# A four-layer residual chain on one core: the order of splits, gathers, stores and loads at seven places between the stages, and a third buffer for the units' raw weights

### What does this kernel compute?

```python
# x: (32, 64, 1024) float32; four index vectors of 32 entries, one per batch row
x = x + einsum('bct,bcd->bdt', x, W0[cond])                       # condition layer, L0
def lora_add(base, inp, A, B):                                     # per-row adapter of rank 16
    t = einsum('bri,bni->bnr', A[0][lora], inp)
    return base + einsum('bor,bnr->bno', B[0][lora], t) * 0.5
gate = lora_add(einsum('bnh,fh->bnf', x, W_gate), x, A_gate, B_gate)   # F = 2752
up   = lora_add(einsum('bnh,fh->bnf', x, W_up),   x, A_up,   B_up)
act  = silu(gate) * up
x = x + lora_add(einsum('bnf,hf->bnh', act, W_down), act, A_down, B_down)
x = x + (causal long convolution of x with a generated kernel, + x*D) * (t < length)   # L2
x = x + einsum('bct,bcd->bdt', x, W3[subj]) + bias[subj]           # subject layer
```

### What does the change do?

Raw weights of the units: a third buffer is added, in the place of a down buffer, and the loads of the second pass and of the first frame's blocks are issued one step sooner. First down steps of the first pass: both halves of their split are moved, on ScalarE behind the fourth and fifth copy of the second condition layer, on VectorE behind the adapter's products. First frame of the first pass: TensorE's rest adapter goes behind Q7, and VectorE's weight sums behind the add into t5. GpSimd: the eight stores of the second half's input are tied to other down steps, the residual loads of the second pass start two steps later, and the first adapter's gather goes between the residual loads. SyncE: the 2 MB load of x1 moves from down step 50 to 60 of the second pass.

```diff
@@ -162,11 +162,12 @@
         (whl,), _ = place(top, [("whl", [P, 2, 2, KB, P], F32R)])
 
         (raw,), sum_base = place(raw_base, [("raw", [P, 4, KH, P], F32)])
-        (wraw,), _ = place(raw_base, [("wraw", [P, 2, KB, P], F32)])
+        (wraw0, wraw1), _ = place(raw_base, [("wraw0", [P, KB, P], F32), ("wraw1", [P, KB, P], F32)])
         (asum,), ev_base = place(sum_base, [("asum", [P, 3, KH, P], F32)])
 
         (u2, t5, u3, g0, g1), hl_base = place(ev_base, [(n, [P, TOK], F32) for n in "u2 t5 u3 g0 g1".split()])
-        (lr_raw,), _ = place(sum_base, [("lr_raw", [P, 8, P], F32)])
+        (lr_raw, wraw2), _ = place(sum_base, [("lr_raw", [P, 8, P], F32), ("wraw2", [P, KB, P], F32)])
+        wraw = (wraw0, wraw1, wraw2)
         (t32,), _ = place(hl_base - TOK * 4, [("t32", [P, TOK], F32)])
 
 
@@ -248,7 +249,7 @@
         x_hi = sem("x_hi")
         x_lo = sem("x_lo")
         silu_table = sem("silu_table")
-        w_in = [sem(f"w_in{i}") for i in range(2)]
+        w_in = [sem(f"w_in{i}") for i in range(3)]
         w_hi = sem("w_hi")
         w_lo = sem("w_lo")
         w_used = sem("w_used")
@@ -340,10 +341,10 @@
         UNIT_W = {"rest": 0, 0: 2, 1: 4, 2: 6, 3: 8}
 
 
-        UNIT_RAW = {"rest": 1, 0: 0, 1: 1, 2: 0, 3: 1}
+        UNIT_RAW = {"rest": 1, 0: 2, 1: 0, 2: 1, 3: 2}
         UNIT_HL = {"rest": 1, 0: 0, 1: 0, 2: 0, 3: 0}
 
-        RAW_PASS = (8, 9)
+        RAW_PASS = (4, 5, 8)
 
 
         T_STEPS = 3 * 4 + 4 * 2
@@ -414,7 +415,7 @@
         def unit_views(u, kh):
 
             ks = slice(kh * KH, kh * KH + KH)
-            r = wraw[:, UNIT_RAW[u], :, :].rearrange("p a b -> p (a b)").rearrange(
+            r = wraw[UNIT_RAW[u]][:, :, :].rearrange("p a b -> p (a b)").rearrange(
                 "p (b g k r) -> p g b k r", b=HB, g=2, r=RANK)
             h, l = (whl[:, UNIT_HL[u], i, ks, :].rearrange("p k (g b r) -> p g b k r", g=2, r=RANK)
                     for i in range(2))
@@ -423,7 +424,7 @@
         def rest_views(kh):
             ks = slice(kh * KH, kh * KH + KH)
             b = UNIT_HL["rest"]
-            return wraw[:, UNIT_RAW["rest"], ks, :], whl[:, b, 0, ks, :], whl[:, b, 1, ks, :]
+            return wraw[UNIT_RAW["rest"]][:, ks, :], whl[:, b, 0, ks, :], whl[:, b, 1, ks, :]
 
         def ad_views(j):
 
@@ -448,7 +449,7 @@
             def load_unit(p, u):
 
                 buf = UNIT_RAW[u]
-                dst = wraw[:, buf, :, :].rearrange("p a b -> p (a b)").rearrange("p (b w) -> p b w", b=HB)
+                dst = wraw[buf][:, :, :].rearrange("p a b -> p (a b)").rearrange("p (b w) -> p b w", b=HB)
                 for b in range(HB):
                     at = p * 2 * CB + u * HB + b
                     k = sp.value_load(ids[0:1, at:at + 1], min_val=0, max_val=NLORA - 1)
@@ -539,7 +540,7 @@
             def down_loads(p):
                 for s in range(ND):
                     load_down(p, s)
-                    if p and s == 50:
+                    if p and s == 60:
 
                         sp.wait_ge(d_ev, n_evd(1, 4, 1))
                         for i in range(4):
@@ -553,7 +554,7 @@
                 first_lo = p * W_PASS + 2
 
                 def load_rest():
-                    sp.dma_start(wraw[:, UNIT_RAW["rest"], :, :], wrest[:, :, :]).then_inc(w_in[1], 16)
+                    sp.dma_start(wraw[UNIT_RAW["rest"]][:, :, :], wrest[:, :, :]).then_inc(w_in[1], 16)
 
                 if p == 0:
                     load_x(0, range(2))
@@ -568,24 +569,32 @@
                 else:
                     sp.wait_ge(d_lo, n_lo(0, ND - 4))
                     load_rest()
+                    sp.wait_ge(d_lo, n_lo(0, ND - 3))
+                    load_unit(p, 0)
                     sp.wait_ge(d_lo, n_lo(0, ND - 1))
-                    load_unit(p, 0)
+                    load_unit(p, 1)
                 sp.wait_ge(w_lo, first_lo + UNIT_W["rest"])
-                load_unit(p, 1)
+                if p == 0:
+                    load_unit(p, 1)
+                else:
+                    load_unit(p, 2)
                 sp.wait_ge(w_lo, first_lo + UNIT_W[0])
-                load_unit(p, 2)
+                if p == 0:
+                    load_unit(p, 2)
+                else:
+                    load_unit(p, 3)
                 if p == 0:
                     sp.wait_ge(l0_copied, KH)
                     store_x0(0, 0)
                 sp.wait_ge(w_lo, first_lo + UNIT_W[1])
-                load_unit(p, 3)
+                if p == 0:
+                    load_unit(p, 3)
+                load_block(0, A11)
+                load_block(0, A21)
                 if p == 0:
                     sp.wait_ge(l0_copied, NQ)
                     store_x0(1, 1)
                 sp.wait_ge(w_lo, first_lo + UNIT_W[2])
-                load_block(0, A11)
-                load_block(0, A21)
-                sp.wait_ge(w_lo, first_lo + UNIT_W[3])
                 load_block(0, A12)
                 load_block(0, A22)
 
@@ -760,7 +769,10 @@
 
             def residual_in(p, at):
 
+
                 for i, (m, c) in enumerate(((0, 0), (1, 1), (0, 1), (1, 0))):
+                    if i == 2:
+                        load_adapt(p, 0)
                     for half in range(2):
                         pool.wait_ge(d_lo, n_lo(p, at + 2 * i))
                         lbs = slice(4 * m + 2 * half, 4 * m + 2 * half + 2)
@@ -770,7 +782,7 @@
             pool.wait_ge(l0_copied, NP * NQ)
             for c in range(2):
                 for i, lbs in enumerate(quarters):
-                    pool.wait_ge(d_lo, n_lo(0, 3 + 8 * c + 2 * i))
+                    pool.wait_ge(d_lo, n_lo(0, (1, 2, 4, 5, 7, 8, 20, 22)[4 * c + i]))
                     k = slice(2 * i % KH, 2 * i % KH + 2)
                     pool.dma_start(x0_dram[NP + c, :, lbs, :], xraw[:, i // 2, c, k, :]).then_inc(x0b_stored, 16)
             pool.wait_ge(x_sum, X_SUMS * NP)
@@ -778,7 +790,8 @@
             pool.wait_ge(x0_stored, 16 * 2)
             pool.wait_ge(x0b_stored, 16 * 8)
             residual_in(0, 24)
-            for i in range(3):
+            store_x1(0)
+            for i in range(1, 3):
                 load_adapt(0, i)
                 store_x1(i)
             load_adapt(0, 3)
@@ -817,8 +830,8 @@
             pool.wait_ge(kzero_ready, 1)
             pool.dma_start(k_dram[:, T:KROW], kzero[:, :]).then_inc(k_stored, 16)
 
-            residual_in(1, 21)
-            for i in range(3):
+            residual_in(1, 23)
+            for i in range(1, 3):
                 load_adapt(1, i)
             pool.wait_ge(kg, KG_K)
             pool.dma_start(k_dram[:, 0:T].rearrange("h (a j) -> a h j", j=LS),
@@ -873,7 +886,7 @@
 
             def unit_hi(p, u, kh):
                 buf = UNIT_RAW[u]
-                act.wait_ge(w_in[buf], 16 * (RAW_PASS[buf] * p + {"rest": 1, 0: 4, 1: 5, 2: 8, 3: 9}[u]))
+                act.wait_ge(w_in[buf], 16 * (RAW_PASS[buf] * p + {"rest": 1, 0: 4, 1: 4, 2: 5, 3: 8}[u]))
                 if u == "rest":
                     if p:
                         act.wait_ge(*step_done(0, ND - 3))
@@ -970,7 +983,7 @@
                     a_split(p, f + 1, Q2)
                     act.wait_ge(prod, n + USED_AT[Q3])
                     a_split(p, f + 1, Q3)
-                else:
+                elif p:
                     down_hi(p, 0)
                     down_hi(p, 1)
                 act.wait_ge(ev, n_ev(p, f) + 4)
@@ -1111,6 +1124,8 @@
                     act.wait_ge(ws_stored, 16 * LEFT)
                     for q in range(NQ):
                         l0_copy(1, q)
+                        if q in (3, 4):
+                            down_hi(0, q - 3)
                     down(0, {2: [lambda: form_hi(1, 0)], 5: [lambda: form_hi(1, 1)], 9: [lambda: form_hi(1, 2)],
                              11: [lambda: save_p1(0)], 14: [lambda: form_hi(1, 3)], 18: [lambda: form_hi(1, 4)],
                              24: [lambda: form_hi(1, 5)], 42: [form_last]})
@@ -1270,12 +1285,16 @@
                 if not zero:
                     pe.wait_ge(ev, e - 4)
                 product(p, f, Q5, BC, True).then_inc(prod, 1)
-                a_down(p, f - 1)
+                rest_late = zero and p == 0
+                if not rest_late:
+                    a_down(p, f - 1)
                 if zero:
                     pe.wait_ge(x_lo, p * NPROD + 6)
                 else:
                     pe.wait_ge(ev, e - 3)
                 product(p, f, Q7, BE, True).then_inc(prod, 1)
+                if rest_late:
+                    a_down(p, f - 1)
                 pe.wait_ge(p1_copied, n_f(p, f + 1, 1))
                 product(p, f, Q2, BA, False)
                 pe.wait_ge(lb_lo, n_f(p, f + 1, 1))
@@ -1862,13 +1881,16 @@
                 dve.wait_ge(p1_copied, n_f(p, f + 1, 1))
                 dve.wait_ge(prod, n + 2)
                 tt(u2[:, :], ps[:, BB, :], u2[:, :], ALU.add).then_inc(ev, 1)
-                if not last:
+                sums_first = p or not isinstance(f, int) or f > 0
```

(7 more changed lines are left out.)

### What did one profiled run look like?

The page is one execution under the profiler, slowest core; times in us unless marked ns, Lnnn a source line. Parts: engine busy times, 40 slices in busy tenths (PEclk is TensorE's granted clock), DMA queues, the critical chain, the costliest instruction groups (busy, mean ns, idle before and its releaser), DMA issues.

```text
span 1717.1 us, 27107 instructions
## 1 busy us (share of the span) xinstructions
PE 1656.9 (96%) x8664; PEld 1420.6 (83%) x8664; DVE 1266.4 (74%) x1801; ACT 709.3 (41%) x1075; POOL 460.5 (27%) x525
## 2 busy tenths in 40 slices
PE   6899999999998998999999999999999999989998
PEld 6778888888887877888888888888887787879997
DVE  4877778777874875765777777777758987658887
ACT  4433333333332543433333333333334633346656
POOL 6135654444442010002121222222211100443330
PEclk9999999999999999999999999999999999999999
DMA  8545655554556687775333333333327877667744
GB/s 242 192 149 162 187 177 158 167 158 161 161 162 239 224 280 269 243 268 174 111 119 106 117 119 104 113 119 107 116 94 234 270 245 242 230 244 244 239 167 196
DMA packets 148090, 313.73 MB, mean 183 GB/s; under 512 B 18243, under 2 KB 42979, under 8 KB 146755
## 3 DMA queue, kind: packets, MB, share of 16 engines
q1 hardware_dynamic: 110578, 218.17, 39.2%
q0 software_dynamic: 20176, 63.43, 11.6%
q10 hardware_dynamic: 17280, 31.46, 4.9%
HBM read 249.78 MB, written 69.50 MB: 186 GB/s over the span
## 4 chain that ended last, share of the span: by engine, by line
PE 73%; DVE 11%; DMA 6%; issue 4%; POOL 2%; ACT 2%; SPq 1%; another core or an unknown queue 1%; ACTq 0%; DVEq 0%; POOLq 0%
PE ps L1168 55%; PE ps L1437 5%; PE ps L1206 4%; PE ps L1434 3%; DVE dhl L1915 3%; DMA ysub<-act_dram 2%; DMA draw<-in_bd,row_d 1%; PE ps L1466 1%; POOL wbd L658 1%; PE ps L1247 1%; PE ps L1245 1%; DVE draw L1927 1%; DVE xop L1819 1%; PE ps L1450 1%; ACT dhl L855 1%
## 5 line engine op out<-in xcount | busy, mean ns | idle before, releaser
L1168 PE MATMUL ps<-xop,aop_a 128*128 128x512 f32 x2016 | 474.4, 391 | 0.8 <-DVE aop_a L1842 0.8
L1168 PEld LDWEIGHTS ps<-xop,aop_a 128*128 128x128 f32 x2016 | 373.9, 188 | 75.3 <-issue 1.0
L1168 PE MATMUL ps<-dhl 128*128 128x512 f32 x1680 | 390.4, 393 | 8.5 <-DVE dhl L1915 8.4
L1168 PEld LDWEIGHTS ps<-dhl 128*128 128x128 f32 x1680 | 315.8, 189 | 80.2 <-DVE dhl L1915 14.9
L1168 PE MATMUL ps<-xop,aop_b 128*128 128x512 f32 x1512 | 368.7, 393 | 4.9 <-issue 3.1
L1168 PEld LDWEIGHTS ps<-xop,aop_b 128*128 128x128 f32 x1512 | 280.6, 190 | 60.4 <-issue 5.3
L855 ACT ACTIVATE dhl<-draw 128x1024 fp32r<-128x1024 f32 x156 | 164.6, 1059 | 264.8 <-PE ps L1168 155.1
L1915 DVE TENSOR_TENSOR dhl<-draw,dhl 128x1024 fp32r<-128x1024 f32 x156 | 189.8, 1221 | 78.2 <-ACT dhl L855 76.1
L658 POOL DMA_INDIRECT lb_raw<-in_bgu,row_b x168 | 176.9, 1053 | 76.5 <-issue 38.7
L672 POOL TENSOR_SCALAR row_b<-row_b 128x4 int32<-128x4 int32 x40 | 22.6, 566 | 529.4 <-DVE lb_hl L1859 529.4
L1842 DVE TENSOR_TENSOR aop_b<-raw,aop_b 128x512 fp32r<-128x512 f32 x84 | 61.4, 731 | 81.1 <-ACT aop_b L855 80.9
(11 more groups left out here) (240 smaller groups left out, 2307.9 us busy)
## 6 DMA issues: line engine op xcount, KB each, us to landing
raw<-in_wgu SPq DMA_DIRECT2D x168, 256.0 KB
draw<-act_dram SPq DMA_DIRECT2D x140, 256.0 KB
rtoep<-k_dram SPq DMA_DIRECT2D x64, 512.0 KB, 4.4
draw<-ws_dram SPq DMA_DIRECT2D x80, 256.0 KB
draw<-in_wd SPq DMA_DIRECT2D x76, 256.0 KB
ysub<-act_dram SPq DMA_DIRECT2D x60, 256.0 KB
wsum<-in_wds SPq DMA_DIRECT2D x20, 512.0 KB
act_dram<-t ACTq DMA_DIRECT2D x40, 256.0 KB, 2.1
```

What stands on the lines that cost most here:

```text
L1168: ins = pe.matmul(bank, wt, r, start=start and k == 0 and n == 0, stop=stop and k == nk - 1 and n == 2, skip_group_check=True)
```

### How long did it take before?

| what | value |
|---|---|
| time, median of 3 runs | 1714.29 us (1710.01 to 1715.8) |
| profiled execution, its own time | 1718.79 us |
| its span in the profile | 1717.1 us |
| TensorE busy | 1656.9 us, 96% |
| VectorE busy | 1266.4 us, 74% |
| ScalarE busy | 709.3 us, 41% |
| GpSimd busy | 460.5 us, 27% |
| granted TensorE clock, mean | 0.986 of full speed |
| bytes moved by DMA | 313.73 MB, 183 GB/s over the span |

### What was expected?

TensorE, busy for 96% of the span, was taken as the bound, so only its idle time and slow-clock stretches could go. Terms of 26.6 us, less 3 to 4 for new waits, gave 1691 us, range 1681 to 1702.

### What happened to the run time?

The edit saved 1.8% of the run time.

The changed kernel took 1683.55 us (median of 4 runs, 1679.54 to 1686.19) against 1713.23 us before (4 runs, 1710.01 to 1715.8): a ratio of 0.9823, with a 95% interval of 0.9807 to 0.9839. That is 29.7 us less. The span of the profile after is 1678.1 us; TensorE is busy for 1639.8 us of it (98%), and its mean granted clock is 0.997.

The account below looks back on a forecast made before the run.

Parts of the forecast that it names:

- Splits out of the last frame: End of first frame loop: two down splits no longer precede the t5 add; gaps 3.64, 1.67 and slow clock 1.5 go, 6.9 us.
- Gather ahead of the last residual loads: Down stage's adapter: its gather no longer queues behind the last residual load; gap 5.55 and slow clock 1.5 go, 7.0 us.
- Load of x1 ten steps later: Second down stage: the 2 MB load leaves the stretch with the gap of 2.92; 4.4 us with the clock.
- Moved stores: Stores moved in a stretch where DMA is 86% busy: about 1.5 us gained.
- First frame: Rest's adapter behind Q7, sums behind t5 add: 3.4 of 5.2 us gaps gained; first bank's copy and u3 add end last.
- Third buffer: Units of second pass: loads start one step sooner; about 3.4 us of the 3.27 gap and slow matmuls behind it returns.
- New waits: Whole kernel: transfers squeezed into less time and new small waits take back 3 to 4 us.
- strongest way to the other side: Down steps 4 to 7: later loads queue among six stores, TensorE waits 4 us at six steps; about 1716 us; slower 0.02.

### Why was the prediction right, and where its sum was off?

The kernel became 29.7 us faster (1713.2 to 1683.6, ratio 0.9823, interval 0.9807 to 0.9839), because TensorE waits less at the borders of the stages, and no longer runs at its lower clock behind the gaps that went. Three of the edits carry most of it: put back alone, the order of two down splits cost 7.3 us, the place of one gather about 7.4, and that of a 2 MB load 6.6. Between a second profile of the kernel before and the one after, TensorE's idle time falls from 60.3 to 38.3 us, and its busy time from 1651.9 to 1639.8 us for the same 8664 matmuls.

Forecast were 23 us (1691 us, 1681 to 1702): six terms of together 26.6 us, less 3 to 4 for new waits. The stages say where the gain lies; both columns are one execution each, the one of before the second profile of it.

| stage | before, us | after, us | gain, us |
|---|---|---|---|
| first frame | 31.35 | 27.83 | 3.5 |
| end of the frame loop to the first down step | 24.27 | 15.80 | 8.5 |
| down steps 0 to the adapter of step 31 | 95.57 | 87.04 | 8.5 |
| that adapter's 16 matmuls | 3.78 | 2.08 | 1.7 |
| units of the second pass | 33.19 | 33.18 | 0.0 |
| second down stage | 240.36 | 232.12 | 8.2 |

The rows add up to 30.4 us, of the 34.1 by which these two spans differ; the rest are pieces of about 1 us in other stages, and the execution after was 4 us faster than its kernel's median.

**Splits out of the last frame, 6.9 us in the sum (its own parts, gaps of 3.64 and 1.67 and 1.5 for the clock, make 6.8).** Right, by mechanism and size. With these two splits alone put back the stretch from the second condition layer's first product to the first down step took 22.78 us and not 15.80, and the kernel 1690.8 us: 7 us. VectorE's two splits wait for a down tile that lands late (ScalarE sat idle for 7.52 us until it did), and the add that frees a bank for the second condition product stood behind them in VectorE's program. TensorE waited for data that it did not need yet.

**Gather ahead of the last residual loads, 7.0 us.** Right. Put back, the wait ahead of the adapter was 6.15 us again and its matmuls took 3.66 us. The run as a whole lost 12.2 us, because the later residual loads of the second pass make its gather late too when it stands behind them; that part, 4.8 us in the second down stage, the kernel before did not have. 12.2 - 4.8 leaves 7.4 by the times; the stage and the adapter alone lost 8.2 to 9.0.

**Load of x1 ten steps later, 4.4 us.** Right, and a little small. Put back alone, it cost 6.6 us in the time and 5.9 in the second down stage, but some of that lies ahead of the load and cannot be its work. Between the adapters on either side of it the stretch took 79.33 us and not 74.47: 4.9 us, of which the gap is 3.03, and the 84 matmuls behind it 1.6 (20.86 us, and 19.3 at the rate of a row at full speed in the changed kernel, 111 in 25.45 us). I had counted the gap of 2.92 that the kernel before had and a flat 1.5 for the clock. That kernel's own row said more, as its 84 matmuls took 22.24 us, about 3 more than at full speed.

**Moved stores, 1.5 us.** Too small: put back alone, three gaps of together 3.1 us returned, and the stage from the first down step to the adapter was 2.3 to 3.2 us longer than in the runs with the stores moved. The time, 1687.1 us, agrees, but its interval overlaps that of the changed kernel.

**First frame, 3.4 of the 5.2 us of gaps.** Right. With its edits and the third buffer put back, the frame took 30.53 us, against 27.83: 2.7 us; against the second profile of before it is 3.5. As forecast, the waits changed owner. The copy of the first bank now ends a wait of 2.04 us. The add of u3, which was to be the second, ends none in the profile after, where the add into t5 still makes TensorE wait 1.95 us instead of 3.08. But it ended a wait of 1.24 to 1.25 us in four other runs in which this frame was as changed, as here with only the load of x1 put back:

```profile
88.42 0.74 PE L1221 MATMUL ps<-t_hl,lb_hl 128*128 128x256 f32 x4 [1.24 <-DVE u L1901]
```

**Third buffer, 3.4 us.** Wrong. The wait of 3.27 us that it was to remove was not a property of the kernel before: profiled again, with its two buffers, it waited 0.32 us there, and the units took 33.19 us, as with three. A third kernel, with two buffers and most of the other edits, waited 0.37. So one of three profiles with two buffers shows the late load. The step that failed was to take a gap ended by a transfer, seen once, for one that comes every time. No run here shows a gain by the third buffer; whether it would help in an execution in which that load comes late again stays open.

**New waits, 3 to 4 us taken back.** Wrong. The first down stage moves the same tiles in 8.5 us less, at 308 GB/s and a DMA share of 0.91, and TensorE idles 0.5 us in its first 87. The strongest way to the other side, loads of steps 4 to 7 that queue behind six stores, did not happen: the only gap in that stretch is one of 0.51 us at 594.88, some 47 us in.

So two of the forecast's errors, 3.4 us for a buffer that gave nothing and 3 to 4 for waits that did not come, cancel by luck, and the 7 us by which it fell short lie in the gather, the load and the stores, each somewhat too small, and in what no run assigns.

Run by run, putting the parts back cost 7.3 us (splits), 7.4 (gather, without the second pass), 6.6 (x1), 3.5 (stores) and 3.2 (first frame and third buffer): 28.0 of the 29.7 us. All five hang on the one median of the changed kernel, and the runs of one kernel lie 3 to 11 us apart from the lowest to the highest, so this sum is good to several us only. By the stages it is 7.0, 8.2 to 9.0, 4.9, 2.3 to 3.2 and about 3: 25 to 27 us, and some 3 to 4 us are assigned to no edit.

On the queue behind the x1 load: in the run with that load at its old place, a transfer of 256 KB issued 1.5 us after the 2 MB, on the same queue, was waited for until 10.1 us after its issue. The Trainium skill, "DMA: Bandwidth & Descriptors", section "Queues, rings and completion order", says that each DMA engine takes the descriptors of one ring in ring order. The trace agrees as far as it goes: what was issued behind the large load came late. But the DMA engines were busy all the time there (from 1402 to 1408 us, at 385 GB/s), so a tile on any queue might have come late, and no run moved the load to another queue.

### What carries over to other kernels?

An engine's program is a queue: ahead of a stage's border, look for work of the next stage that waits for a transfer and stands in front of work that the bottleneck waits for now; moving it behind gave 7 us at one border here. The same holds for an issuing queue, where a small gather stood behind large loads, and a 2 MB load stood in front of tiles that were due within 10 us. Price a gap with the slow matmuls behind it, from their own row; and take a gap that a transfer ends as the kernel's own only when a second execution shows it too.

### What did the runs show of the hardware that was not expected?

The same idle time of TensorE does not always cost the same. Twelve matmuls behind a gap of 2.04 us took 3.06 us in the profile of the changed kernel, at a granted clock of 1.00, and 4.61 us in the run with the gather put back, behind a gap of 2.04 us too, at 0.62 over the stretch. These are the two rows and, under each, the stretch with its granted clock (third number from the end), first of the changed kernel and then of the other:

```profile
76.96 3.06 PE L1183 MATMUL ps<-xop,aop_b 128*128 128x512 f32 x12 [2.04 <-ACT u L868]
...
76.96:79.86 2.90, 2.90 (x13) 2.36 (x13) 1.90 (x3) 0.36 (x1) 0.63 (x2) 1.00 0.99 357
```

```profile
77.25 4.61 PE L1180 MATMUL ps<-xop,aop_b 128*128 128x512 f32 x12 [2.04 <-ACT u L865]
...
77.25:81.70 4.45, 4.45 (x13) 3.50 (x14) 2.87 (x5) 0.63 (x1) 1.86 (x3) 0.62 0.98 324
```

The first ran at the upper level of 2.4 GHz throughout, and the second for most of its time at 1.2 GHz. The Trainium skill, "TensorE: Matmul & The Clock Gate", section "What's actually happening", lists two states of the clock, 1.2 and 2.4 GHz, and says that the same kernel shows another number of slow matmuls from run to run. These rows, of the same code at this place, agree, and so do the two profiles of the kernel before: where the second condition layer's third group of 16 matmuls starts, they took 2.02 us behind a gap of 1.67 us in one execution, and 3.75 behind a gap of 1.40 in the other.

Two executions of the kernel before differed by 6.1 us in when the first unit began (33.16 and 27.05 us), with the same code, and by 2.4 us in its second units (35.60 and 33.19). A comparison of two single traces carries such pieces along: the spans here differ by 39.0 us, the medians by 29.7.
